# High parts of the weights written by casting DMAs from GpSimd instead of by ScalarE and VectorE

### Which function is being tuned?

```python
# recurrent block, per sequence of 128 rows of 512
xm = xa[:, :, None] + sx[:, :, None] * (maa_stack + xxx)
r, k, v, g = xr @ Wr.T, xk @ Wk.T, xv @ Wv.T, silu(xg @ Wg.T)
out = scan(step, s0, (r, k, v, w))             # 128 steps, 32 heads of 16
x1 = x + groupnorm(out) * g @ Wo.T
x = x1 + sigmoid(xr2 @ Wfr.T) * (square(relu(xk2 @ Wfk.T)) @ Wfv.T)
# twice: cross-attention, 16 heads of 128, on the same ctx
qh, kh, vh = layer_norm(x) @ wq + bq, ctx @ wk + bk, ctx @ wv + bv
x = x + softmax(qh @ kh.T / sqrt(128)) @ vh @ wo + bo
# MLP, 512 -> 2048 -> 512
x = x + gelu(layer_norm(x) @ w_fc1 + b_fc1) @ w_fc2 + b_fc2
```

### What does the change do?

The high part of a unit comes by a second DMA from the same HBM weights straight into `w_hi`, issued by GpSimd, the destination's type being fp32r. `CAST_AT` gives the step of GpSimd's program in which each is issued: the step after the last use of the slot. The first ten are issued at the start. `raw` is still loaded by SyncE, since `w_lo` needs it.

```diff
+def cast_steps():
+    at, step = {}, 0
+    for n in range(RING, len(UNITS)):
+        step = max(step, LAST_STEP[UNITS[n - RING]] + 1)
+        step += STEPS[step][0][0] == "recur"
+        at.setdefault(STEPS[step][0], []).append(n)
+    return at
...
+    def cast_unit(pool, n):
+        wait_slot(pool, n)
+        pool.dma_start(w_high[n % RING][:, :], w_in[n]).then_inc(hi_loaded[n % RING], 16)
+
     def split_low(pool, kind, number):
+        for n in CAST_AT.get((kind, number), ()):
+            cast_unit(pool, n)
         for n in SPLIT_AT.get((kind, number), ()):
+            wait_raw(pool, n)
+            pool.wait_ge(hi_loaded[n % RING], 16 * (n // RING) + 16)
             for piece in range(2):
-                pool.wait_ge(w_hi[piece], n + 1)
                 nc.gpsimd.tensor_tensor(w_piece(n, 1, piece), raw_piece(n, piece), w_piece(n, 0, piece).bitcast(F32),
                                         ALU.subtract).then_inc(w_lo, 1)
-
-    def split_high_act(act, kind, number):
-        for n in SPLIT_AT.get((kind, number), ()):
-            wait_raw(act, n)
-            nc.scalar.activation(w_piece(n, 0, 0), raw_piece(n, 0), ACT.Copy).then_inc(w_hi[0], 1)
-
-    def split_high_dve(dve, kind, number):
-        for n in SPLIT_AT.get((kind, number), ()):
-            wait_raw(dve, n)
-            nc.vector.tensor_copy(w_piece(n, 0, 1), raw_piece(n, 1)).then_inc(w_hi[1], 1)
...
     def gpsimd(pool):
         nc.gpsimd.memset(zeros[:, :, :], 0.0).then_inc(zero_ready, 1)
+        for n in range(RING):
+            s.cast_unit(pool, n)
```

More of the change, by code:

```diff
@@ L133 @@
 SPLIT_AT = split_steps()
+def cast_steps():
[5 more added lines that the diff above has]
+    return at
+CAST_AT = cast_steps()
 def keys_made(kind, number):
@@ L192, in weights_and_keys @@
     col_ready, sel_ready, k_bias_set = sem("col_ready"), sem("pair_sel_ready"), sem("k_bias_set")
-    w_hi = [sem("w_hi_act"), sem("w_hi_dve")]
+    hi_loaded = [sem(f"hi_loaded{i}") for i in range(RING)]
     w_lo = sem("w_lo")
@@ L358, in weights_and_keys @@
                   o_mm=o_mm, parts=parts, place_keys=place_keys, prepare_biases=prepare_biases, proj_mm=proj_mm,
-                  q_bias=q_bias, s_mm=s_mm, sel_ready=sel_ready, split_high_act=split_high_act,
-                  split_high_dve=split_high_dve, split_low=split_low, v_bias_lo=v_bias_lo, v_gone=v_gone, v_lo=v_lo,
+                  q_bias=q_bias, s_mm=s_mm, sel_ready=sel_ready, cast_unit=cast_unit,
+                  split_low=split_low, v_bias_lo=v_bias_lo, v_gone=v_gone, v_lo=v_lo,
                   v_s=v_s, value=value, value_high=value_high, value_low=value_low, wait_banks=wait_banks,
@@ L547, in scalar @@
         s.kv_high(act, kv_raw)
-        s.split_high_act(act, "rank", 0)
-        s.split_high_act(act, "mix", 0)
         act.wait_ge(td_mm, 1)
@@ L565, in scalar @@
         for n in range(1, len(MIXES)):
-            if n >= 2:
-                s.split_high_act(act, "mix", n - 1)
             if n + 1 < len(MIXES):
@@ L598, in scalar @@
         s.value_high(act, 0)
-        s.split_high_act(act, "group", 0)
         act.wait_ge(gn_var, 1)
@@ L603, in scalar @@
         s.value_high(act, 1)
-        s.split_high_act(act, "wo", 0)
         for c in range(C + 1):
@@ L622, in scalar @@
             nc.scalar.activation(c_sq[:, c, :], c_cen[:, c, :], ACT.Square).then_inc(c_squared, 1)
-        s.split_high_act(act, "norm2", 0)
         act.wait_ge(c_var, 1)
@@ L643, in scalar @@
         s.value_high(act, 7)
-        s.split_high_act(act, "fk", 0)
         for c in range(C):
@@ L651, in scalar @@
             nc.scalar.activation(key[:, c, :], BB[c], ACT.Relu).then_inc(fk_relu, 1)
-        s.split_high_act(act, "fr", 0)
         for c in range(C):
@@ L658, in scalar @@
             nc.scalar.activation(gate[:, c, :], BA[c], ACT.Sigmoid).then_inc(fr_gate, 1)
-        s.split_high_act(act, "fv", 0)
         for u in keys_made("fv", 0):
@@ L721, in vector @@
             blend(mix_x, seqs(sx, c), xa, V_MAAX, c).then_inc(mix_in, 1)
-        s.split_high_dve(dve, "rank", 0)
-        s.split_high_dve(dve, "mix", 0)
         dve.wait_ge(sel_ready, 2)
@@ L743, in vector @@
                 s.kv_low(dve, kv_raw)
-            if 1 <= n < 4:
-                s.split_high_dve(dve, "mix", n)
         for c in range(C):
@@ L783, in vector @@
         s.value_low(dve, 0)
-        s.split_high_dve(dve, "group", 0)
         dve.wait_ge(gn_dev, 1)
@@ L801, in vector @@
         s.value_low(dve, 2)
-        s.split_high_dve(dve, "wo", 0)
         s.key_low(dve, 3)
@@ L811, in vector @@
             nc.vector.tensor_tensor(c_cen[:, c, :], x[:, c, :], C_MEAN_B, ALU.subtract).then_inc(c_centered, 1)
-        s.split_high_dve(dve, "norm2", 0)
         dve.wait_ge(c_dev, 1)
@@ L838, in vector @@
         s.value_low(dve, 7)
-        s.split_high_dve(dve, "fk", 0)
         for c in range(C + 1):
@@ L848, in vector @@
             nc.vector.tensor_tensor(key_sq[:, c, :], key[:, c, :], key[:, c, :], ALU.mult).then_inc(fk_square, 1)
-        s.split_high_dve(dve, "fr", 0)
         for c in range(C):
@@ L861, in vector @@
             s.value_low(dve, u)
-        s.split_high_dve(dve, "fv", 0)
     def tensor(pe):
@@ L1127, in turn @@
             behind_probs, behind_context, behind_output, behind_mean, behind_var = KV_TURN[n]
-            s.split_high_act(act, "turn", n)
             if n:
@@ L1161, in head @@
                 s.value_high(act, u)
-            s.split_high_act(act, "head", g)
         for a in range(ATT):
@@ L1169, in scalar @@
         for j in range(FC):
-            s.split_high_act(act, "mlp", j)
             act.wait_ge(f_mm, j + 1)
@@ L1233, in turn @@
             behind_probs, behind_context, behind_output, behind_mean, behind_var = KV_TURN[n]
-            s.split_high_dve(dve, "turn", n)
             if n:
@@ L1269, in head @@
             maximum(g)
-            s.split_high_dve(dve, "head", g)
             if g % H:
@@ L1288, in vector @@
         for j in range(FC):
-            s.split_high_dve(dve, "mlp", j)
             dve.wait_ge(g_hi, j + 1)
```

### What does the profiler show before the change?

The page is one execution under the profiler, slowest core; times in us unless marked ns, Lnnn a source line. Parts: engine busy times, 40 slices in busy tenths (PEclk is TensorE's granted clock), DMA queues, the critical chain, the costliest instruction groups (busy, mean ns, idle before and its releaser), DMA issues.

```text
span 576.8 us, 8852 instructions; the slowest of 8 cores (561.5 to 576.8 us)
## 1 busy us (share of the span) xinstructions
PE 494.9 (86%) x3194; PEld 436.7 (76%) x3194; DVE 414.1 (72%) x789; ACT 233.6 (41%) x633; POOL 309.5 (54%) x261
## 2 busy tenths in 40 slices
PE   7799866777779977798799999797999999877996
PEld 5469854555557866797798989786989899757996
DVE  4697989999967679855567677755576776527773
ACT  3634600000026332534455555534555555425541
POOL 0184945555535837820557575770375756214992
PEclk9759979999998978898899999988899999957999
DMA  8942410000003324242234334242043342421501
GB/s 228 338 140 74 149 70 1 1 1 0 1 1 109 110 77 143 74 147 73 74 110 147 111 127 147 93 147 74 32 151 114 121 149 95 145 74 35 184 2 38
DMA packets 16363, 56.35 MB, mean 98 GB/s; under 512 B 2112, under 2 KB 2496, under 8 KB 16192
## 3 DMA queue, kind: packets, MB, share of 16 engines
q1 hardware_dynamic: 16320, 55.78, 28.7%
HBM read 55.25 MB, written 0.52 MB: 97 GB/s over the span
## 4 chain that ended last, share of the span: by engine, by line
PE 55%; DVE 28%; issue 10%; ACT 5%; DMA 1%; POOL 1%; DVEq 0%; SPq 0%; ACTq 0%
PE psum L1362 12%; PE psum L1303 8%; PE psum L344 7%; PE psum L326 6%; DVE w_hi L248 5%; PE psum L1316 4%; DVE r_inflow L767 4%; PE psum L868 4%; DVE a_neg_max L1193 2%; PE psum L1333 2%; PE psum L897 2%; DVE r_in_lo L676 1%; PE psum L341 1%; PE psum L1389 1%; PE psum L1394 1%
## 5 line engine op out<-in xcount | busy, mean ns | idle before, releaser
L237 POOL TENSOR_TENSOR w_lo<-raw,w_hi 128x512 fp32r<-128x512 f32 x192 | 262.4, 1397 | 212.0 <-ACT w_hi L243 195.4
L248 DVE CAST w_hi<-raw 128x512 fp32r<-128x512 f32 x96 | 73.2, 793 | 2.2 <-DMA raw<-in_weights 2.2
L1303 PE MATMUL psum<-a_h_hi,w_hi 128*128 128x256 f32 x192 | 56.3, 293 | 7.4 <-DVE a_h_lo L251 7.2
L1362 PE MATMUL psum<-a_c_hi,w_hi 128*128 128x256 f32 x192 | 57.8, 301 | 2.4 <-DVE a_c_lo L255 2.3
L243 ACT ACTIVATE w_hi<-raw 128x512 fp32r<-128x512 f32 x96 | 55.6, 622 | 1.5 <-DMA raw<-in_weights 1.5
L1303 PE MATMUL psum<-a_h_hi,w_lo 128*128 128x256 f32 x192 | 55.3, 288 | 0.0
L1362 PE MATMUL psum<-a_c_hi,w_lo 128*128 128x256 f32 x192 | 55.2, 287 | 0.0
L1303 PE MATMUL psum<-a_h_lo,w_hi 128*128 128x256 f32 x192 | 55.2, 287 | 0.0
L1362 PE MATMUL psum<-a_c_lo,w_hi 128*128 128x256 f32 x192 | 55.1, 287 | 0.0
L1303 PEld LDWEIGHTS psum<-a_h_hi,w_hi 128*128 128x128 f32 x192 | 37.6, 196 | 9.1 <-issue 6.4
L1362 PEld LDWEIGHTS psum<-a_c_hi,w_hi 128*128 128x128 f32 x192 | 37.4, 195 | 5.9 <-issue 3.5
(11 more groups left out here) (189 smaller groups left out, 1409.3 us busy)
## 6 DMA issues: line engine op xcount, KB each, us to landing
raw<-in_weights SPq DMA_DIRECT2D x96, 512.0 KB, 3.5
r_sel_r<-in_sel_r SPq DMA_DIRECT2D x1, 1024.0 KB, 19.5
x<-in_x SPq DMA_DIRECT2D x1, 512.0 KB, 4.8
r_m<-in_sel_v SPq DMA_DIRECT2D x1, 512.0 KB, 6.7
r_k_t<-in_sel_v SPq DMA_DIRECT2D x1, 512.0 KB, 8.3
r_gate<-in_ctx SPq DMA_DIRECT2D x1, 512.0 KB, 11.6
out<-x SPq DMA_DIRECT2D x2, 256.0 KB, 2.1
r_mix<-in_mix SPq DMA_DIRECT2D x1, 320.0 KB, 4.8
```

The lines of the kernel that those rows point to most:

```text
L237: nc.gpsimd.tensor_tensor(w_piece(n, 1, piece), raw_piece(n, piece), w_piece(n, 0, piece).bitcast(F32), ALU.subtract).then_inc(w_lo, 1)
L248: nc.vector.tensor_copy(w_piece(n, 0, 1), raw_piece(n, 1)).then_inc(w_hi[1], 1)
L1303: mm = nc.tensor.matmul(dst, wp[a][:, off + c * P:off + c * P + P], src[b][:, c, :], start=c == 0 and i == 0, stop=c == C - 1 and i == len ...
L1362: mm = nc.tensor.matmul(out_bank(c), wp[a][:, PIECE + c * P:PIECE + c * P + P], src[b][:, :], start=False, stop=last and c % 2 == 1 and i ...
```

### How long did it take before?

| | before |
|---|---|
| time, median of 3 | 575.81 us (572.54 to 583.7) |
| the profiled execution: span | 576.8 us (of the three times only 583.7 us is longer) |
| PE, DVE, ACT, POOL busy | 494.9, 414.1, 233.6, 309.5 us |
| DMA | 56.35 MB, 28.7% of 16 engines for the SyncE queue |
| chain that ended last | PE 55%, DVE 28%, issue 10%, ACT 5% |

### What happened to the run time?

Slower: a run takes 25.1% more time than it did.

With the casting DMAs the kernel takes 718.32 us (716.22 to 720.78, four runs) against 579.17 us of the kernel before on the same chip (four runs, the three of the table above among them): by the ratio 1.2508, 95% interval 1.2439 to 1.2578. The profiled execution took 719.2 us, with a span of 717.4 us. All eight cores are long (699.5 to 717.4 us), and their mean granted clock is 0.754 to 0.874, where it was 0.920 to 0.946 before.

A forecast was written before the change was run, and what follows sets the result against it. The prediction took TensorE as nearly bounding the kernel in the heads, and short VectorE and ScalarE steps outside them. Its sum was 575.8 - 17 + 3 = 562 us, 80% between 546 and 588 us.

The forecast's parts named there:

- VectorE's casts are on the chain, and 17 us come back: Of 28 us of VectorE casts on the chain, 17 return: recurrent tail 8, heads 6, mixes stage and two turns 3.
- In the heads the chain can only fall to TensorE's own work: In the heads, two stretches leave TensorE 12.5 us idle; half of it, 6 us, was taken as gain.
- After the start a unit has heads of slack, so no stall there: After the start, a unit has whole heads of slack beside its 3.5 us of landing, so no stall was expected.
- The ten early casting DMAs delay the start by 3 us: At the start, ten casting DMAs compete with loads of x, constants and first units, delaying the mixes by perhaps 3 us.
- The way to a loss was a half-rate DMA or an issue of over 2 us: First projections wait 10 to 15 us for low parts and TensorE waits in the recurrent tail: about 592 us.

### Why was the prediction wrong?

The main cause of the 139 us is a wait that the change made: VectorE's operations on SBUF stand still until GpSimd's unbroken run of weight subtractions is over. It takes three things at once: subtractions that no longer wait for their place in VectorE's program, runs of them without a break, and DMAs that GpSimd issues directly before a run. Taking away any one gave over half of the time back: 119 us with the old place restored by one-column signals, which also make GpSimd wait between an issue and a run (599.3 us), 75 us with the runs broken by a wait between subtractions (643.2 us), 113 us with the later casting DMAs left out (605.6 us). The doubled reads issued by SyncE instead gave 604.0 us, so the traffic alone is not the cause.

Point by point:

- *VectorE's casts are on the chain, and 17 us come back.* Something of this size was there where the order was kept: of two kernels with the same transfers and order, the one without casts was 19.7 us faster (599.3 against 619.0 us), but part of that is VectorE's waiting for the DMAs' landing in the slower one. In the changed kernel the gain is lost in what follows.
- *In the heads the chain can only fall to TensorE's own work.* This step failed. It took the casts as work alone. They were also the signal on which GpSimd began to subtract, behind the scaling of the row maximum (`a_neg_max`) in VectorE's program. Without it GpSimd begins when TensorE frees a slot, issues a DMA and subtracts, just as VectorE comes to that scaling. This operation on 128x2 elements then took 1.79 us in the mean, 0.52 us before, and in single heads 4.8 us, the whole of four subtractions. In the heads of the two attention layers TensorE's busy share fell from 91 and 97% to 78 and 77%, with a granted clock of 0.77 and 0.87 there against 0.96 in both before. How much of the loss is clock was not separated.
- *After the start a unit has heads of slack, so no stall there.* Slack in the weights was there: TensorE's longest wait in the MLP, 12.9 us, was for VectorE's low part of the activations, which was held by subtractions of units that TensorE needed only later. A producer that is early did harm by being early all at once: fourteen subtractions without a break.
- *The ten early casting DMAs delay the start by 3 us.* The term was mis-sized: some 11 us, by the kernel with signals in which the first ten units were cast as before (588.6 against 599.3 us).
- *The way to a loss was a half-rate DMA or an issue of over 2 us.* An issue of 2 us did not come, and the DMA was not what set the time. An issue took 0.55 us, and a casting DMA landed after 6.1 us beside a plain one's 4.5 us. The loss came through a wait between VectorE and GpSimd, which the prediction didn't have among its ways.

Part of the sign could have been read before. In the kernel before, VectorE's cast has a mean of 0.79 us and its scaling of two columns one of 0.52 us, beside subtractions of 1.3 us; single scalings took 0.17 us there, so in the mean this one was waiting. That shows holds of up to one subtraction, not the long ones. The Trainium skill, "SBUF — State Buffer", section "Who interferes with whom", says that VectorE, in a two-port mode or with two SBUF inputs, contends with GpSimd for a shared pair of SBUF ports under an exclusive lock, and that whoever issues first has it for the whole instruction. The kernel without the later DMAs agrees: VectorE waited up to 1.15 us, less than one subtraction. The changed kernel goes beyond it, with 4.8 us over four subtractions and up to 15.5 us; there the measurement decides.

What stays open: why a run directly behind a DMA that GpSimd issues lengthens the hold from one subtraction to the run, and why in one such run on each core it mostly did not (45 operations held for one subtraction only). How much of what the signals gave back is due to the place in the order, and how much to the wait between issue and run, was not separated. Whether a plain DMA from GpSimd does the same as a casting one was not tried.

### What carries over to other kernels?

When work is moved off an engine, ask what its completion was ordering, not only what it cost; where a slow producer kept another engine's bursts in place, put a cheap signal in its stead (599.3 against 718.3 us here). Read tiny operations with long durations as a shared resource, and look at who runs beside them before you give the other engine more freedom. Keep long runs of GpSimd operations on SBUF apart from DMAs that GpSimd issues, by a wait between the issue and the run, and from the moments at which VectorE's short SBUF operations are on the chain.

### What did the runs show of the hardware?

- In the changed kernel 186 operations of VectorE with their operands in SBUF were held until GpSimd's unbroken run of subtractions ended, and lengthened by up to 15.5 us. Each of these runs began directly behind a DMA that GpSimd issued. In one more run of this kind on each core, 45 operations were held for one subtraction only.
- With the later DMAs left out, 322 of 322 held operations were let in after one subtraction, lengthened by at most 1.15 us, though the subtractions followed each other as closely. In the kernel with signals, where GpSimd waited between the issue and the run, 41 of 41 that began within 7.3 us of an issue were let in after one subtraction too.
- VectorE's operations that read PSUM were not stretched by the runs of the changed kernel (225, none by over 0.12 us), nor was its reciprocal of `r_gate` in SBUF (1.75 us in such a run on every core).
- A casting DMA of 512 KB, fp32 to fp32r, cost GpSimd 0.55 us and landed in 6.1 us (median) in the changed kernel. In the kernel with signals the doubled reads ran at 177 GB/s over the span of the slowest core, with the same program on the other seven, and it took 599.3 us.
